# A top-1 mixture-of-experts layer, computed on rows sorted by expert instead of by every expert on every row

## The diff under test

The rows of the last expert layer are sorted by expert on the chip. A one-hot table of each row's expert is counted by matmuls with a triangular matrix, which gives each row its place in the sorted order; comparisons of these places with a row of numbers give permutation matrices, and eight matmuls gather the rows into sorted order, transposed. The 512 sorted rows are four tiles of 128. Since the experts' rows are contiguous in that order, 11 pairs of tile and expert (4 + 8 - 1) cover every row, whatever the data. For each pair ("segment") TensorE computes the hidden layer of one tile and one expert in plain f32 (`hidden`, 8 matmuls of 128 columns) and its output (`outputs`, 4 matmuls). Tile and expert of the nine middle segments are read from a table into registers of TensorE and ScalarE; ScalarE copies the first weights of the segment into a double buffer. VectorE adds the output rows to their tile with a mask (`gather`). At the end 16 matmuls bring the rows back into their order (`sent_back`), and VectorE adds them to the result times the router's weight. The weights of all experts are loaded ahead, into memory that the masks and values of the cross attention leave free, batch by batch; some tables are made on GpSimd earlier, and the intermediate of the causal attention moves to the memory of two weight buffers.

```diff
+        home2 = sb("home2", [P, S2 + G * KT * HG * VC])
+        vaug = home2[:, S2:].rearrange("p (g t n) -> p g t n", g=G, t=KT)
...
+        home = sb("home", [P, 2 * B * H * D])
+        a_all = home[:, 0:B * H * D].rearrange("p (b n) -> p b n", b=B)
...
-        w2_all = a_all[:, :, :].rearrange("p b (e n) -> p (b e) n", n=FC * D)
-        wide1 = w_f.rearrange("p (a n) -> p a n", a=2)
-
-        WF = 2 * FC * P
-        wide_hi = kp_f[:, 0:2 * WF].rearrange("p (a n) -> p a n", a=2)
-        wide_lo = kp_f[:, 2 * WF:4 * WF].rearrange("p (a n) -> p a n", a=2)
-        x5_hi = kp_f[:, 4 * WF:4 * WF + B * S]
-        x5_lo = kp_f[:, 4 * WF + B * S:4 * WF + 2 * B * S]
+        PAIR = B + E - 1
+        w1_all = home[:, :].rearrange("p (e n) -> p e n", e=E)
+        w2_all = home2[:, 0:E * FC * D].rearrange("p (e n) -> p e n", e=E)
+        order = kp_f[:, 0:B * B * S].rearrange("p (b n) -> p b n", b=B)
+        x5_hi = kp_f[:, B * B * S:(B + 1) * B * S]
+        x5_lo = kp_f[:, (B + 1) * B * S:(B + 2) * B * S]
+        used[0] = 0
+        hid = view([2, FC * P])
+        sil1 = view([2, FC * P])
+        acc1 = view([B, D])
+        back = view([B, B * S])
+        used[0] = ARENA - 2 * 2 * FC * P
+        w_now = view([2, 2 * FC * P])
...
+            def weights_home(b):
+
+                sp.wait_ge(*at("smx", (b + 1) * G * HC * HG))
+                for e in (b, B + b):
+                    sp.dma_start(w1_all[:, e, :], T["L1_ffn_w1"][e, :, :]).then_inc(mark("w1_1"), 16)
+
+            def second_home(n):
+
+                e0 = n * (E // 2)
+                sp.dma_start(w2_all[:, e0:e0 + E // 2, :].rearrange("p e (c d) -> p (e c) d", c=FC),
+                             T["L1_ffn_w2"][e0:e0 + E // 2, :, :].rearrange("e (c p) d -> p (e c) d", p=P)) \
+                    .then_inc(mark("w2_1"), 16)
+
+            second_home(0)
...
-            sp.wait_ge(*at("orow", B))
-
-            def load_expert(e, p):
-                sp.dma_start(wide1[:, p, :], T["L1_ffn_w1"][bass.ds(e, 1), :, :]
-                             .rearrange("a d n -> d (a n)")).then_inc(mark("w1_1_%d" % p), 16)
-
-            for p in range(2):
-                load_expert(p, p)
-            for n in range(2):
-                sp.dma_start(w2_all[:, n * E // 2:(n + 1) * E // 2, :].rearrange("p e (c d) -> p (e c) d", c=FC),
-                             T["L1_ffn_w2"][n * E // 2:(n + 1) * E // 2, :, :]
-                             .rearrange("e (c p) d -> p (e c) d", p=P)).then_inc(mark("w2_1"), 16)
-            with sp.Fori(1, E // 2) as i:
-                for p in range(2):
-                    sp.wait_ge(*at("e1_lo", i * 2 + p - 1))
-                    load_expert(i * 2 + p, p)
+                weights_home(b - 1)
+
+            sp.wait_ge(*at("st_ps", B * G * (KT // 2)))
+            weights_home(B - 1)
+            sp.wait_ge(*at("pv", B * G * (KT // 2)))
+            second_home(1)
...
-            def wide_parts(i, p):
-
-
-                e = i * 2 + p
-                if static(e) and e >= E:
-                    return
-                act.wait_ge(*at("w1_1_%d" % (p % 2), (i + p // 2) * 16 + 16))
-                if not (static(e) and e < 2):
-                    act.wait_ge(*at("e1_h_ps", (e - 1) * FC))
-                act.activation(wide_hi[:, p % 2, :], wide1[:, p % 2, :], ACT.Copy).then_inc(mark("e1_hi"), 1)
-
-            wide_parts(0, 0)
...
+            act.wait_ge(*at("ln5"))
+            act.activation(x5_hi, xn[:, :, :].rearrange("p b d -> p (b d)"), ACT.Copy).then_inc(mark("x5_hi"), 1)
             copy(xnT[:, :], PS[:, 0, :], "ln5_T_ps", 1, "ln5_T")
-            act.wait_ge(*at("ln5_T"))
-            act.activation(x5_hi, xnT[:, :], ACT.Copy).then_inc(mark("x5_hi"), 1)
             act.wait_ge(*at("r1_max"))
             act.activation(pr[:, :, :], lg[:, :, :], ACT.Exp).then_inc(mark("r1_exp"), 1)
             act.activation(warm[:, 2:3], ones[:, 0:1], ACT.Silu)
-
-            def step1(i, p):
-                if not stage(i, p)[0]:
-                    return
-                wide_parts(i, p + 1)
-                for c in range(FC):
-                    n = (i * 2 + p) * FC + c
-                    act.wait_ge(*at("e1_h_ps", n + 1))
-                    if not (static(n) and n < 2):
-                        act.wait_ge(*at("e1_h", n - 1))
-                    act.activation(sil[:, c % 2, :], PS[:, 2 * (c % 2), :], ACT.Silu).then_inc(mark("e1_sil"), 1)
-
-            experts(act, step1)
+            copy(xnT[:, :], PS[:, 3, :], "xg_ps", 1, "xg")
+
+            def weights_now(k):
+
+                if k == 1:
+                    act.wait_ge(*at("tab"))
+                    act.wait_ge(*at("w1_1", 16 * E))
+                if k >= 3:
+                    act.wait_ge(*at("e1_g", k - 1))
+                e = act.value_load(segi[0:1, 0, k:k + 1], min_val=0, max_val=E - 1)
+                act.activation(w_now[:, k % 2, :], w1_all[:, bass.ds(e, 1), :].rearrange("p a n -> p (a n)"), ACT.Copy)                     .then_inc(mark("w_now"), 1)
+
+            weights_now(1)
+            for k in range(PAIR):
+                act.wait_ge(*at("e1_a", k + 1))
+                if k >= 2:
+                    act.wait_ge(*at("e1_h", k - 1))
+                act.activation(sil1[:, k % 2, :], PS[:, 4 + 2 * (k % 2), :], ACT.Silu).then_inc(mark("e1_sil"), 1)
+                if k + 2 < PAIR - 1:
+                    weights_now(k + 2)
...
             layer_norm(xs, xn, "ln5", stats_of=False)
             dve.wait_ge(*at("x5_hi"))
-            dve.tensor_tensor(x5_lo, xnT[:, :], x5_hi.bitcast(F32), ALU.subtract).then_inc(mark("x5_lo"), 1)
-            router_softmax("r1", rb1[:, :])
-            best(pr[:, :, :], oh[:, :, :])
-            ch(dve.tensor_tensor(wgt[:, :, :], oh[:, :, :].rearrange("p b e -> p e b"),
-                                 pr[:, :, :].rearrange("p b e -> p e b"), ALU.mult))
-            ch(dve.memset(acc[:, :], 0.0))
-
-            def step1(i, p):
-                cur, prev = stage(i, p)
-                if cur:
-                    wide_rest(i, p + 1)
-                    for c in range(FC):
-                        dve.wait_ge(*at("e1_sil", (i * 2 + p) * FC + c + 1))
-                        if c == 0:
-
-                            dve.wait_ge(*at("e1_y%d" % (p % 2), i + p // 2))
-                        dve.tensor_tensor(hT[:, p % 2, c * B * S:(c + 1) * B * S], sil[:, c % 2, :],
-                                          PS[:, 2 * (c % 2) + 1, :], ALU.mult).then_inc(mark("e1_h"), 1)
-                if prev:
-                    combine(i * 2 + (p - 1), (p + 1) % 2, i + (p + 1) // 2, 1)
-
-            experts(dve, step1, ch)
-            dve.tensor_tensor(xs[:, :, :], xs[:, :, :], acc[:, :].rearrange("p (b d) -> p b d", b=B), ALU.add) \
-                .then_inc(mark("x6"), 1)
+            dve.tensor_tensor(x5_lo, xn[:, :, :].rearrange("p b d -> p (b d)"), x5_hi.bitcast(F32), ALU.subtract) \
+                .then_inc(mark("x5_lo"), 1)
+
+
+            by_expert = picked[:, :, :].rearrange("p e b -> p b e")
+            flat = picked[:, :, :].rearrange("p e b -> p (e b)")
+            dve.wait_ge(*at("r1_ps"))
+            ch(dve.tensor_tensor(lg[:, :, :], PS[:, 1, 0:B * E].rearrange("p (b e) -> p b e", b=B),
+                                 bc(rb1[:, :].unsqueeze(1), [P, B, E]), ALU.add))
+            ch(dve.tensor_reduce(out=s4[:, :], in_=lg[:, :, :], axis=AX.X, op=ALU.max))
+            ch(dve.tensor_tensor(oh[:, :, :], lg[:, :, :], bc(s4[:, :].unsqueeze(2), [P, B, E]), ALU.is_equal))
+            ch(dve.tensor_tensor(oh[:, :, :], oh[:, :, :], bc(lastfirst[:, :].unsqueeze(1), [P, B, E]), ALU.mult))
+            ch(dve.tensor_reduce(out=r4[:, :], in_=oh[:, :, :], axis=AX.X, op=ALU.max))
+            dve.tensor_tensor(by_expert, oh[:, :, :], bc(r4[:, :].unsqueeze(2), [P, B, E]), ALU.is_equal) \
+                .then_inc(mark("r1_oh"), 1)
+            dve.tensor_tensor(lg[:, :, :], lg[:, :, :], bc(s4[:, :].unsqueeze(2), [P, B, E]), ALU.subtract) \
+                .then_inc(mark("r1_max"), 1)
+            dve.wait_ge(*at("r1_tot_ps"))
+            dve.tensor_copy(totals[:, :], PS[0:B * E, 1, P:2 * P]).then_inc(mark("r1_tot"), 1)
+            dve.wait_ge(*at("r1_oh"))
+            dve.wait_ge(*at("pos_ps"))
+            dve.tensor_copy(offset[:, :], PS[:, 2, B * E:B * E + E])
+            ch(dve.tensor_tensor(oh[:, :, :].rearrange("p b e -> p (b e)"), flat, PS[:, 2, 0:B * E], ALU.mult))
+            dve.tensor_reduce(out=place[:, :], in_=oh[:, :, :].rearrange("p b e -> p (b e)")
+                              .rearrange("p (e b) -> p b e", b=B), axis=AX.X, op=ALU.add).then_inc(mark("pos"), 1)
+            dve.wait_ge(*at("pos"))
+            dve.wait_ge(*at("iota_row"))
+            for b in range(B):
+                dve.tensor_scalar(order[:, b, :], iota_row[:, :], place[:, b:b + 1], None, ALU.is_equal) \
+                    .then_inc(mark("order"), 1)
+
+
+            dve.wait_ge(*at("tables"))
```

(240 more changed lines are left out.)

## The program it belongs to

```python
x = x + _L1_attn_ref(_layernorm(x, axis=-1), ...)
x = x + _L1_ffn_ref(_layernorm(x, axis=-1), ...)   # the last step

def _L1_ffn_ref(hidden_states, router_w, router_b, w1, w2):
    x = hidden_states.reshape(-1, d)               # 512 x 128
    logits = x @ router_w + router_b               # 8 experts
    route = softmax(logits, axis=1)
    max_prob, max_ind = max(route), argmax(route)
    for e in range(8):
        h = x @ w1[e]                              # 128 -> 1024
        a, g = split(h, 2, axis=1)                 # 512 each
        y = silu(a) * g @ w2[e]                    # 512 -> 128
        out = where((max_ind == e)[:, None], y, out)
    return out * max_prob
```

## Baseline

| what | value |
|---|---|
| time, median of 3 runs | 741.23 us (739.89 to 741.25) |
| time of the profiled execution | 739.98 us |
| its span on the core | 738.2 us |
| mean granted TensorE clock | 0.984 of full speed |
| busy: TensorE matmul | 684.3 us (93%) |
| busy: VectorE | 508.7 us (69%) |
| busy: ScalarE | 407.5 us (55%) |
| busy: GpSimd | 125.4 us (17%) |
| the chain of waits, by engine | PE 63%, DVE 15%, ACT 12%, issue 7% |

### Profiler output for the unedited kernel

One profiled execution on the slowest core, in us unless ns is written; L12 is line 12 of the kernel. 1 busy time (PEld: TensorE's weight loads), 2 busy tenths in 40 slices (PEclk: granted clock), 3 DMA queues, 4 the chain that ended last, 5 costly groups with the idle time before them and its releaser, 6 DMA issues.

```text
span 738.2 us, 20474 instructions
## 1 busy us (share of the span) xinstructions
PE 684.3 (93%) x7861; PEld 474.6 (64%) x7861; DVE 508.7 (69%) x1359; ACT 407.5 (55%) x1451; POOL 125.4 (17%) x178
## 2 busy tenths in 40 slices
PE   4799999999889998799988999999999998879997
PEld 4577777777657686499843555555555554458886
DVE  5678778788659445722268988888888942765554
ACT  2888888888743505354322666666666673233331
POOL 5222433224332001200010111111111000100000
PEclk9999999999999999999999999999999998999999
DMA  6200010200505012177440076176185005012100
GB/s 184 60 16 3 18 57 7 68 0 20 230 17 61 1 30 86 22 164 147 67 114 1 2 101 82 52 102 89 44 103 72 2 3 169 3 56 60 57 0 14
DMA packets 39391, 44.02 MB, mean 60 GB/s; under 512 B 7819, under 2 KB 33302, under 8 KB 37014
## 3 DMA queue, kind: packets, MB, share of 16 engines
q1 hardware_dynamic: 39318, 43.02, 27.9%
HBM read 25.71 MB, written 0.26 MB: 35 GB/s over the span
## 4 chain that ended last, share of the span: by engine, by line
PE 63%; DVE 15%; ACT 12%; issue 7%; POOL 1%; DMA 1%; POOLq 0%; ACTq 0%; DVEq 0%; SPq 0%
PE banks L1604 57%; ACT sb_maskT L841 9%; PE banks L1607 6%; DVE sb_arena L1143 3%; DVE sb_xn L1082 1%; POOL sb_rstd L673 1%; DVE sb_arena L1240 1%; DVE sb_kw L1152 1%; DVE sb_stats L1069 1%; DVE sb_qss L1222 1%; DMA sb_w<-in_L_xattn_w_in 1%; DVE sb_xn L1447 1%; DVE sb_a_all L1198 0%; ACT sb_kw L862 0%; POOL sb_arena L469 0%
## 5 line engine op out<-in xcount | busy, mean ns | idle before, releaser
L995 ACT ACTIVATE sb_w<-banks 128x1024 f32<-128x1024 f32 x128 | 131.1, 1024 | 80.9 <-PE banks L1604 80.5
L1604 PE MATMUL banks<-sb_kp 128*128 128x512 f32 x576 | 155.3, 411 | 7.1 <-DVE sb_kp L1188 3.1
L841 ACT ACTIVATE sb_maskT<-banks 128x128 f32<-128x128 f32 x512 | 135.0, 336 | 11.8 <-PE banks L1604 7.6
L841 ACT ACTIVATION_READ_ACCUMULATOR sb_maskT<-banks 128x1 f32 x512 | 125.7, 269 | 0.0
L1604 PEld LDWEIGHTS banks<-sb_kp 128*128 128x128 f32 x576 | 104.2, 192 | 33.0 <-ACT sb_msq L844 4.1
L1604 PE MATMUL banks<-sb_arena 128*32 128x256 f32 (+5 forms) x2160 | 94.7, 306 | 11.4 <-DVE sb_arena L1143 8.0
L1447 DVE CUSTOM_DVE_ANT_0 sb_arena<-banks,sb_a_all 128x512 f32<-128x512 f32 x128 | 88.4, 691 | 22.4 <-PE banks L1604 22.2
L1604 PEld LDWEIGHTS banks<-sb_arena 128*32 128x32 f32 (+2 forms) x2160 | 68.2, 114 | 41.5 <-DVE sb_arena L1143 11.4
L1447 DVE CUSTOM_DVE_ANT_0 sb_xn<-banks,sb_a_all 128x512 f32<-128x512 f32 x128 | 87.8, 686 | 0.0
L1604 PE MATMUL banks<-sb_w,sb_vaug 128*9 128x128 f32 x2048 | 80.4, 275 | 0.6 <-ACT sb_w L995 0.6
L1143 DVE TENSOR_TENSOR sb_arena<-sb_arena,sb_kw 128x1024 f32<-128x1024 f32 x64 | 75.5, 1222 | 1.9 <-DVE sb_kw L1152 0.7
(11 more groups left out here) (300 smaller groups left out, 999.9 us busy)
## 6 DMA issues: line engine op xcount, KB each, us to landing
sb_kp<-sb_ctxT_hi SPq DMA_DIRECT2D x64, 128.0 KB, 4.4
sb_ctxT_hi<-in_ctx SPq DMA_DIRECT2D x16, 256.0 KB, 3.8
sb_arena<-in_ctx SPq DMA_DIRECT2D x16, 256.0 KB, 4.6
sb_w<-in_L_ffn_w SPq DMA_DIRECT2D x16, 256.0 KB, 4.5
sb_kp<-sb_ctxT_lo SPq DMA_DIRECT2D x32, 128.0 KB, 4.5
sb_w<-in_L_ffn_w SPq DMA_DIRECT2D x8, 512.0 KB, 3.6
sb_ctxT_lo<-in_mask_Bx1xSxS_ik SPq DMA_DIRECT2D x1, 1024.0 KB, 5.6
sb_mask_x<-in_mask_Bx1xSxS_ik SPq DMA_DIRECT2D x1, 1024.0 KB, 7.6
```

What stands on the lines that cost most here:

```text
L841: act.activation(sq[:, j % 2, h * D:(h + 1) * D], PS[:, 1 + 2 * (j % 2) + h // 4, h % 4 * D:(h % 4 + 1) * D], ACT.Square, accum_out=ss[:, ...
L995: act.activation(pexp[:, t % 2, :], PS[:, 2 * (t % 2):2 * (t % 2) + 2, :] .rearrange("p a n -> p (a n)"), ACT.Exp, scale=float(D) ** -0.5) \
L1604: return pe.matmul(dst, lhsT, rhs, start=start, stop=stop, skip_group_check=True)
```

## Timing with the edit

The kernel now needs 4.9% less time.

The changed kernel takes 704.89 us (median of 4 runs, 703.5 to 716.4) against 741.22 us before: a ratio of 0.951, with a 95% interval of 0.948 to 0.953, so some 36 us less. The profiled execution took 705.88 us, with a span of 704.2 us against 738.2 us; it is the slowest of the three runs that agree (703.5, 703.9, 705.88), and the fourth (716.4 us, at a lower clock) is left out of the ratio.

A forecast was written before the change was run, and what follows sets the result against it. The prediction took TensorE's matmuls to bound the kernel where the change acts. Its terms summed to 52.0 us for the new stage in place of 79.1, 27.1 us less, giving 714 us with a range of 706 to 727 us.

The forecast's parts named there:

- TensorE bounds the stage: Last expert stage: from 665 to 728 us the chain of waits is one unbroken run of TensorE's matmuls.
- the transfers and the split of the weights give nothing: Weight transfers move into the attention and should not be waited for; the split was hidden before; no gain from either.
- The sum of 52.0 us for the new stage: Expert stage from the logits to the last add: 52.0 us in place of 79.1, so 27.1 us less.
- sort, logits to first hidden matmul: Start of the new stage: serial VectorE steps, handoffs, comparisons, gather matmuls and a copy, 8.5 us in all.
- 11 segments: Middle of the new stage: 12 plain f32 matmuls each, 3.15 us a segment, 34.7 us for eleven.
- way back, 16 matmuls: After the segments: sending the rows back takes 16 plain f32 matmuls, 4.2 us.
- handoffs at the end: End of the new stage: handoffs take 0.9 us.
- final adds: End of the new stage: the last adds take 1.1 us.
- register loads: TensorE's queue: one handoff of 0.29 us allowed for each of nine middle segments, 2.6 us; no row prices them.
- the price of a matmul: Segments and way back: four plain f32 matmuls were taken to cost 1.05 us.
- strongest way to the other side: Nine segments: register loads stop TensorE, weight copy cannot run ahead, over 3 us each, about 743 us; chance of slower 0.04.

## Review

### Why the direction was right and the time was too high

**The main cause.** The gain comes from sorting the rows: TensorE computes 11 pairs of a 128-row tile and an expert where it computed 32, and it was and is what sets the end of the stage. The work of one pair is called a segment here: the products with the expert's first weights (the hidden matmuls) and with its second weights. From the first hidden matmul to the final adds TensorE issues 296 matmul records in 33.2 us without a gap, where the old stage had 384 records in 63.0 us in its unbroken stretch alone. With 32 segments computed in the new form, sort and all, the kernel took 759.86 us (one run), slower than the 741.2 us before: each of the 21 added segments cost 2.68 us. Per pair the new form is even the dearer one: the old stage's 384 records, 56 to an expert, took 63.0 us, which is 2.30 us for each tile and expert, against 2.68 us now.

**That TensorE bounds the stage, before and after: right.** The chain of waits is one run of its matmuls in both traces, 63.0 us long before and 36.9 us after. ScalarE and VectorE keep up, as forecast: within 33.2 us they are busy for 15.6 and 20.8 us, 1.4 and 1.9 us for each of eleven segments, where the prediction gave about 2.6 us.

**That the transfers and the split of the weights give nothing: right.** The transfers of the weights were moved into the attention, and no matmul of a segment waits for a weight; the rounded parts and rests into which ScalarE and VectorE split the weights did not hold up the old matmuls either, whose 63.0 us have no gap. The part of the kernel ahead of the last layer ends 0.4 us later in the one profile and no later in another (with constants for the registers the logits are there at 656.2 us, before at 656.5 us).

**The sum of 52.0 us for the new stage: too high by 7.4 us.** The prediction was 714 us (706 to 727); the measured 704.9 us lies just below the range. The way back in the table is the 16 matmuls that put the rows into their old order, and the logits are the router's output. Term by term, in the profile of the changed kernel:

| term | predicted, us | measured, us |
|---|---|---|
| sort, logits to first hidden matmul | 8.5 | 10.2 (8.5 at full clock) |
| 11 segments | 34.7 | 29.5 |
| way back, 16 matmuls | 4.2 | 3.6 |
| handoffs at the end | 0.9 | 0.2 |
| final adds | 1.1 | 1.1 |
| register loads | 2.6 | 0 |

**The step that failed: the price of a matmul.** It set the largest of the misses, 5.8 us in the segments and the way back; the loads (2.6 us) and the handoffs (0.7 us) went the same way, and the sort, 1.7 us longer than forecast, went the other. With the price alone put right the sum gives about 708 us. The price was taken from a group of 8 records (four matmuls) that lasts 1.05 us, so 0.131 us each. That duration holds the tail of the group's last record, which the next group overlaps. The start of one group to the start of the next gives the rate: in the trace after, 16 records take 1.79 us and 8 take 0.89 us, so 0.112 us each. Over 296 records this makes the 5.8 us. A closer reading was open in the trace before: in the loop of experts a group of 8 such records starts at 723.42 us with a duration of 1.05 us, and the next group, of another form, starts 0.81 us later, at 724.23 us. And 32 such records in one group last 3.84 us, so at most 0.120 us each, since only the last one adds its tail.

```profile
723.42 1.05 PE L1604 MATMUL banks<-sb_a_all,sb_arena 128*128 128x128 f32 x8
...
724.23 1.62 PE L1604 MATMUL banks<-sb_kp 128*128 128x512 f32 x6
...
729.53 3.84 PE L1604 MATMUL banks<-sb_a_all,sb_arena 128*128 128x128 f32 x32 [0.52 <-DVE sb_arena L1589]
```

The Trainium skill bears on that rate: its page "TensorE: Matmul & The Clock Gate", section "Wait — 56ns, not 53.3ns?", has one 128-column matmul starting every 55.6 ns at full clock, and "FP8 and Floating Point Precision", section "TensorE Precision Notes", says that a true f32 product is four passes. An estimate from the two is 0.222 us for a matmul of 128 columns in f32; the trace agrees, with two records at 0.112 us.

**The allowance for register loads: 2.6 us were booked, none was measured.** The prediction added 0.29 us for the registers that TensorE loads in each of nine middle segments. With constants in place of the registers the stretch from the first hidden matmul to the final adds took 33.23 us, with the loads 33.24 us. Two loads stay hidden while a segment's matmuls take 2.68 us. With eight loads in place of two for each of nine segments the kernel took 742.48 us: a segment at full clock went from 2.68 to 6.16 us, TensorE stood still for 23.4 us in nine waits, and its clock fell on top of that, to 0.80 on average. The prediction's strongest way to the other side, loads that stop TensorE for over 3 us a segment and a time of about 743 us, comes near to that case. It did not happen with two loads.

**The sort: right in size at full clock, in part by luck.** The prediction gave 8.5 us from the logits to the first hidden matmul. With constants for the registers the profile shows the sort at a granted clock of 1.00, and it took 8.5 us. But the pieces that the prediction priced come to some 6.3 us (six VectorE steps 1.2, four handoffs 1.2, four comparisons 2.8, two gather matmuls 0.5, the copy 0.6), and it does not say where the other 2.2 us lie; its 0.29 us for a handoff is the time that ScalarE was idle ahead of one instruction, which is no transit time. The four comparisons took 1.67 us in place of 2.76 us. Against that stands a wait that was not foreseen: the first hidden matmul (664.74 us) started 0.96 us after the copy that it reads had ended (663.78 us), behind four fillers that stand ahead of it in TensorE's queue. No run leaves these four out.

The comparisons, the copy and the four fillers in the kernel with constants (start, duration, engine, line, operation):

```profile
660.42 1.67 DVE L1625 TENSOR_SCALAR sb_kp<-sb_arena,sb_place 128x512 fp32r<-128x512 f32 x4
...
663.18 0.60 ACT L860 ACTIVATE sb_xnT<-banks 128x512 f32<-128x512 f32 x1 [3.78 <-PE banks L1702]
...
663.88 1.03 PE L1702 MATMUL banks<-sb_identb 128*128 128x512 bf16 x4
```

In the changed kernel's own profile the clock was 0.62 from 656.0 to 660.5 us. The nine filler matmuls, which stand in TensorE's queue ahead of the matmuls that count the rows of each expert, took 3.79 us in place of 2.10 us, and the count came 2.2 us after its input was ready. The clock fell in the kernel before in the same stretch, also to 0.62, so the change is not needed for it. Leaving the nine fillers out does not mend it: that kernel took 709.06 us, and its clock stayed at half further into the sort (0.50 from 660.5 to 665.0 us).

### What to carry to other kernels

Take the rate of a pipelined engine from the start of one group to the start of the next; a duration holds a tail that the next group hides, and over the 296 records of this stage that came to 5.8 us. Count the register loads in one turn of TensorE's queue against the matmul time of that turn: here two loads in a turn of 2.68 us were free, and eight cost 3.5 us a turn at full clock; where the limit lies between them was not measured. Sorting rows on the chip pays when the pairs of tile and expert fall far enough to carry the serial sort: here 11 pairs at 2.68 us and a sort of 8.5 to 10.2 us stand in place of 32 pairs at 2.30 us.

### What was not expected of the hardware

A register load from SBUF costs TensorE's queue between 0.58 and 0.77 us, with what goes with it: an estimate worked out from segments of 6.16 us with eight loads and 2.68 us with two. The Trainium skill's page "Runtime: NRT & Kernel Launch", section "Instruction fetch mechanics", gives about 200 ns for a register loaded from HBM; the loads of this kernel read SBUF, and by the estimate were three to four times as dear.

Fillers work in both directions. The nine ahead of the count of rows delayed it by 2.2 us in the execution at half clock, and by 0.5 us at full clock (ready at 657.56 us, count at 658.07 us, with constants for the registers). Without them TensorE was idle for 1.42 us ahead of the count, its clock was at 0.50 from 660.5 to 665.0 us, and the kernel was some 4 us slower. Whether the clock falls in this stretch differs from one execution to the next: it did in the profiles of the kernel before and after, without the fillers and with eight loads, and not in the ones with constants and with 32 segments. What decides it stays open.
